# Four graph layers in one kernel: the layer-normed message of layer 2 is scaled from PSUM straight into its SBUF tile

**Trace summary.** How to read it: one execution, slowest core, us unless ns; L and a number is a source line. 1 busy time by engine, 2 the same in 40 slices (tenths; PEclk the granted TensorE clock), 3 DMA queues, 4 the chain that set the end, 5 groups by cost and what they waited for, 6 DMA issues and landing times. The chain is left out here.

```text
span 6866.0 us, 124790 instructions
## 1 busy us (share of the span) xinstructions
PE 4506.3 (66%) x25221; PEld 3518.2 (51%) x25222; DVE 4519.2 (66%) x14485; ACT 2666.4 (39%) x7470; POOL 4265.4 (62%) x4668
## 2 busy tenths in 40 slices
PE   5777777503555554665666666767677775988996
PEld 4566665402444443564455555335555554666665
DVE  8777777543444444667545445878888886877777
ACT  1355555302333333667100000944334434544443
POOL 0077777726777776555677776017777771777774
PEclk9988888755555555776666656888888886888877
DMA  1144454467111112442333332013333321333322
GB/s 64 32 145 150 145 151 144 111 50 56 54 54 54 53 54 79 119 119 58 81 79 79 78 80 59 0 36 78 77 78 78 78 71 37 75 72 72 73 72 54
DMA packets 803666, 531.92 MB, mean 77 GB/s; under 512 B 598772, under 2 KB 704072, under 8 KB 803144
## 3 DMA queue, kind: packets, MB, share of 16 engines
q1 hardware_dynamic: 658568, 236.71, 16.0%
q0 software_dynamic: 144960, 293.70, 15.3%
HBM read 402.36 MB, written 127.68 MB: 77 GB/s over the span
## 5 line engine op out<-in xcount | busy, mean ns | idle before, releaser
L1356 POOL DMA_INDIRECT l2e_rows<-l_rows,k_src_of x832 | 799.5, 961 | 600.1 <-POOLq L224 346.9
L1356 POOL DMA_INDIRECT spare<-l_rows,k_dst_of x784 | 748.4, 955 | 384.7 <-issue 237.4
L826 POOL DMA_INDIRECT src_records<-sort_rec,sort_idx x784 | 780.8, 996 | 310.2 <-issue 229.9
L1223 POOL DMA_INDIRECT dst_rows<-l0d_out,l0d_idx x832 | 797.8, 959 | 271.6 <-issue 214.1
L1356 POOL DMA_INDIRECT table<-l_rows,k_dst_of x784 | 740.7, 945 | 296.2 <-issue 238.6
L1182 PE MATMUL l0d_pX<-table,l0d_ohT 128*128 x1664 | 458.3, 455 | 96.8 <-issue 54.8
L2221 PE MATMUL l2e_pV<-l2e_rows,ident 128*128 128x512 f32 x416 | 278.5, 757 | 316.4 <-DMA l2e_rows<-l_rows,k_src_of 316.4
L1182 PEld LDWEIGHTS l0d_pX<-table,l0d_ohT 128*128 128x128 f32 x1664 | 390.7, 324 | 149.8 <-issue 149.8
L1338 PE MATMUL l0m_pR<-l0m_rows,l0m_oh 128*128 128x129 f32 x1664 | 319.4, 357 | 209.8 <-DVE both L1306 135.5
L1594 DVE TENSOR_TENSOR l1e_prod<-l1e_pG,table 128x512 f32 (+1 forms) x196 | 135.5, 691 | 449.0 <-DMA table<-l_rows,k_dst_of 408.5
L1585 ACT ACTIVATE table<-l1e_pD 128x256 f32<-128x256 f32 x196 | 75.1, 383 | 901.9 <-PE l1e_pD L1553 901.9
(11 more groups left out here) (416 smaller groups left out, 13376.2 us busy)
## 6 DMA issues: line engine op xcount, KB each, us to landing
sort_rows<-lo_rows SPq DMA_DIRECT2D x196, 256.0 KB
sort_rec<-rec SPq DMA_DIRECT2D x98, 472.0 KB
l0m_rows<-dst_rows SPq DMA_DIRECT2D x416, 66.0 KB, 2.0
l0m_rows<-dst_rows POOLq DMA_DIRECT2D x416, 66.0 KB
l2e_lrow<-dst_local SPq DMA_DIRECT2D x208, 128.0 KB
table<-src_records SPq DMA_DIRECT2D x196, 128.0 KB
table<-src_records SPq DMA_DIRECT2D x196, 100.0 KB
dst_rows<-l0d_out,l0d_idx POOLq DMA_INDIRECT x832
```

The source lines that it names most:

```text
L826: e.indirect_dma_start(kn.by_src_rec[:, :], bass.IndirectOffsetOnAxis(ap=r["idx"][:, st.quad, j:j + 1], axis=0), r["rec"][:, st.quad, j, : ...
L1223: e.indirect_dma_start(kn.by_dst[:, :], bass.IndirectOffsetOnAxis(ap=r["idx"][:, st.quad, j:j + 1], axis=0), r["out"][:, st.quad, j, :], N ...
L1356: e.indirect_dma_start(r["rows"][:, i % ring, j, 0:width], None, table[:, :], bass.IndirectOffsetOnAxis(ap=columns[:, i * G + j:i * G + j ...
```

**Timings so far.**

- median of 3 runs: 6870.98 us (6867.62 to 6882.02)
- profiled execution: its own time, and its span: 6867.62 us, 6866.0 us
- stage `l2_edges` (first gather to last accumulation): about 4603 to 5673 us of the span
- busy over the span: PE 66%, DVE 66%, POOL 62%, ACT 39%

**Task.**

```python
def layer_norm(x, gamma, beta):
    mu = jnp.mean(x, axis=-1, keepdims=True)
    var = jnp.mean((x - mu) ** 2, axis=-1, keepdims=True)
    return (x - mu) * jax.lax.rsqrt(var + LN_EPS) * gamma + beta
src, dst = (edge_index[0], edge_index[1])
em = jnp.concatenate([x[src], x[dst]], axis=-1)
em = jax.nn.relu(layer_norm(em @ msg_w + msg_b, msg_g, msg_beta))
em = em * edge_weights[:, None]
msgs = jax.ops.segment_sum(em, dst, num_segments=num_nodes)
```

**Patch.**

`scaled` reads `pV` as before and writes its product to the SBUF tile `z` instead of back to `pV`; `shifted` adds beta to `z` in place. The wait for the sums of four steps back, which guards `z`, moves from `shifted` to `scaled`, and the matmuls that refill `pV` wait for `scaled` of four steps back instead of for `shifted` (`affine`).

```diff
@@ tensor: v
-                wait_step(e, r["affine"], st, 4)
+                wait_step(e, r["scaled"], st, 4)
@@ vector: scaled
                 wait_step(e, r["std_ok"], st)
+                wait_step(e, r["summed"], st, 4)
                 for j in range(G):
-                    ins = e.scalar_tensor_tensor(r["pV"][:, st.quad, j, :], r["pV"][:, st.quad, j, :],
+                    ins = e.scalar_tensor_tensor(r["z"][:, st.quad, j, :], r["pV"][:, st.quad, j, :],
                                                  r["rstd"][:, st.par, j:j + 1], row(kn, "msg_g"), ALU.mult, ALU.mult)
@@ vector: shifted
                 wait_step(e, r["scaled"], st)
-                wait_step(e, r["summed"], st, 4)
-                e.tensor_tensor(r["z"][:, st.quad, :, :], r["pV"][:, st.quad, :, :], row(kn, "msg_beta").unsqueeze(1).to_broadcast([P, G, H]), ALU.add
+                z = r["z"][:, st.quad, :, :]
+                e.tensor_tensor(z, z, row(kn, "msg_beta").unsqueeze(1).to_broadcast([P, G, H]), ALU.add
                                 ).then_inc(r["affine"], 1)
```

**Predicted.** The prediction took GpSimd's stream of gathers to bound the stage; VectorE's changes fell inside its slack, the drain gave 0 to 0.5 us, and the sum was about 0, plus up to 2 us: 6871 us, 8 in 10 between 6857 and 6889.

**After the run.** Slower: a run takes 0.55% more time than it did.

The changed kernel takes 6906.64 us (median of 6 runs, 6901.86 to 6911.69), the kernel before 6869.3 us in 6 runs: a ratio of 1.0055, 95% interval 1.0045 to 1.0065. It is slower by 37 us, outside the range that was given.

The account below looks back on a forecast made before the run.

Parts of the forecast that it names:

- The bound: The stage runs at GpSimd's gather pace: four gathers a step, 5.06 us, over 208 steps 1053 of the stage's 1070 us.
- VectorE's own cost: VectorE's step in the stage: addition about +0.02 us, multiplications 0 to 0.03 us less each; at most 0.1 us, inside slack.
- the sum: Forecast change of the kernel's time: about 0, plus up to 2 us if gathers stretch a little.
- if gathers stretch a little: Allowance for slightly longer GpSimd gathers in the stage: up to 2 us on the kernel.
- the other side: Rival: VectorE's added SBUF traffic stretches each of 832 gathers by 20 ns, adding 17 us, 6888 us; slower had chance 0.12.
- its 700 ns: Duration of the nearest VectorE addition or product wholly in SBUF, used to price the stage's addition at about +0.02 us a step.

**Why the prediction was wrong, and what slows the kernel.**

**The main cause.** The kernel was predicted at 6871 us (6857 to 6889) and took 6906.64 us. The addition of beta got a second input in SBUF, and a gather that GpSimd begins while such an operation is running on VectorE is held until it ends: all 73 gathers that began well inside a running addition ended 0.81 to 0.82 us behind its end, where 62 such gathers had taken their usual 940 to 947 ns with one of the addition's inputs in PSUM. The stage is bound by GpSimd's gathers, so each hold-up is added to the time. After the change 59 of 832 gathers took 1.3 us and longer, together 31.0 us above the usual 0.944 us each, where there had been none; the stage grew by 27.4 us in that profile and by 38.1 us in a second one, and the kernel by 37 us (6869.3 to 6906.64 us). With beta read from a PSUM copy and everything else of the change kept, the gathers were back at a mean of 960 ns and the kernel at 0.9995 of its former time (interval 0.9986 to 1.0005). With the addition alone moved to two SBUF inputs in the kernel before, it took 42 us more (6918.27 against 6875.93 us).

**The bound was read rightly.** That the stage goes at the pace of GpSimd's gathers holds. Gathers of 961 ns with 0.305 us between them fill a stretch of 900 us: 684.1 + 217.0 of 900 us. After the change the same sum holds, 689.9 + 211.5 = 901.4 us, with 694 gathers in place of 712. GpSimd's waits for a free `rows` buffer were none in either kernel; the buffer a step takes is that of four steps before it (line 1353 waits for the matmuls of that step), not of three as the description of the kernel has it.

**VectorE's own cost was small, as forecast.** 349 to 339 ns for a multiplication and 679 to 683 ns for the addition, 0.04 us less for four and one of them together (4 x 10 ns less, 4 ns more), in an engine with 0.9 us of slack in a step of 5.06 us. The moved waits cost nothing either: the kernel that had them, with beta in PSUM, was as fast as before.

**The step that failed** is the one from VectorE's own durations to the sum. The prediction found that VectorE's step moves by at most 0.1 us, inside its slack, and so put the sum at about 0, plus up to 2 us "if gathers stretch a little". That last term measured 27.4 and 38.1 us in two executions. The prediction priced the new operand places by VectorE's durations alone. The addition is 683 ns long whether or not it stops GpSimd; its price is paid on another engine's row. The prediction named this course as the other side, but as an unspecified effect of SBUF traffic, with 20 ns a gather (17 us) and a chance of 0.12. Measured were 33 and 46 ns a gather in two executions, and the cause is not traffic in general: multiplications that write SBUF cost nothing, and one more SBUF operand on the addition's reading side brings the whole cost.

**The trace of before showed it.** The last edge stage there has a multiplication on VectorE with both inputs in SBUF, and the prediction used it for its 700 ns. Its effect on GpSimd was in the same trace: the gathers of that stage had a median of 944 ns but a maximum of 1477 ns, and all 7 gathers of 1.3 us and more between 5850 and 6750 us overlap that multiplication, such as the one below. First line 1356 in that stage of the kernel before (ns min/median/max, first and last start us), then the timeline:

```profile
L1356 POOL DMA_INDIRECT spare<-l_rows,k_dst_of x784: 940/944/1477, 5801.6 to 6787.7; - x196
...
6014.57 0.69 DVE L2403 TENSOR_TENSOR l3e_prod<-l3e_prod,spare 128x512 f32 x1 [1.06 <-DMA spare<-l_rows,k_dst_of]
6014.63 1.45 POOL L1356 DMA_INDIRECT spare<-l_rows,k_dst_of  x1 [0.31 <-issue]
```

The gather ends at 6016.08 us, 0.82 us behind the multiplication's end at 6015.26, the distance found after the change. The mean of 954 ns hid it, because that multiplication mostly starts at nearly the same moment as a gather or just after it, and an operation that starts later than the gather does not hold it: 113 of the 182 in that window start between 0.02 us before and 0.15 us after a gather's start. The maximum beside the median was the clue, and the timeline around one outlier would have given the mechanism.

**Why the place of the second input matters.** A gather reads its row numbers from an SBUF tile (`k_src_of`); it was held up by the addition with two SBUF inputs (1.36 and 1.73 us) and not by the one with a PSUM input (0.94 us). The Trainium skill, "SBUF — State Buffer", section "Who interferes with whom", states that a VectorE instruction with two SBUF inputs takes its second one through a read interface shared with GpSimd, and contends with a GpSimd instruction that reads SBUF. The traces agree. The same section of the Trainium skill states that an instruction with at most one SBUF input outside VectorE's two-port modes does not contend; the kernel with beta in PSUM agrees, 960 ns against 961 before. The comparison that builds the transposed one-hot (line 2260) reads one SBUF tensor and does hold gathers, in the kernel before too (up to 1.2 us); in which mode it runs no run here shows.

**What stays open.** How many gathers begin inside the addition varies between executions of one kernel (59 and 74 of 832) and between kernels (101 with the addition alone moved); what sets the phase of the two engines against each other was not isolated. The shared interface itself is what the Trainium skill states; the runs show which operand brings the hold and when it ends.

**What to carry to other kernels.**

Where GpSimd's gathers set the pace, count the SBUF inputs of every VectorE operation beside them before moving an operand from PSUM to SBUF: one operand less in PSUM cost VectorE nothing here, and GpSimd 0.4 us for a gather that began just behind the start of the addition. One constant row copied into a spare PSUM bank kept the rest of the change free of cost (6874.74 against 6875.93 us), though it brought no gain either. In the profile, look at median and maximum of the binding operation and not at the mean, and open the timeline at one outlier.

**What the runs showed of the hardware that was not expected.**

- A gather held up by VectorE ends a fixed time behind the operation that held it: 0.81 to 0.83 us behind the addition with two SBUF inputs (all 59, 74 and 101 gathers of 1.3 us and more in the two profiles of the changed kernel and in the one with the addition alone moved), and 0.81 to 0.83 us behind the comparison of 128x512 bf16 values for 68 of the 71 gathers that began well inside one in the kernel before. Since an undisturbed gather takes 0.944 us, about 0.12 us of it seems to be done by the time the hold ends. That is an estimate from these durations.
- Which of the two began first decides. In the first profile of the changed kernel, nine additions began 0 to 0.05 us behind a gather and ran beside it for 0.7 us; those gathers took 944 to 951 ns, while the 73 that began at least 0.05 us behind an addition were all held.
- A gather that is already held stays held through the next such operation: 1.73 us, with 0.47 us of comparison and then 0.68 us of addition. With the two in the other order none exceeded 1465 ns.
- VectorE's own durations show next to nothing of it: 683 ns for the addition with two SBUF inputs, 679 with one.
